# Token mixing of an RWKV layer: zero-padded 128-row passes for two of three rank-32 passes, and the decay mix in the gate's buffer

## Chip, core and metric

The kernel runs on one core of a Trainium2 chip. The metric is device time in microseconds (us), median of several runs.

## What is computed

Two layers follow each other: an RWKV block over 16 sequences of 100 tokens with 512 channels, and an attention block. The change touches only the token mixing at the front of the RWKV block, for each of five outputs j (decay w, k, v, r, gate g):

```python
xa = _ln(x, ln1_w, ln1_b)
sx = shifted(xa) - xa
t = tanh((xa + sx * maa_x) @ maa_w1).reshape(B, L, 5, 32)
m = einsum('blfd,fdc->blfc', t, maa_w2)        # five products of rank 32
xw = xa + sx * (maa_w + m[:, :, 0])            # and xk, xv, xr, xg in the same way
w = exp(-exp(time_decay + tanh(xw @ decay_w1) @ decay_w2))
r, k, v = xr @ Wr.T, xk @ Wk.T, xv @ Wv.T
g = silu(xg @ Wg.T)
...                                            # recurrence, norms, channel mixing, attention
```

## The kernel before

Channels lie on the 128 partitions (four tiles of channels, CT = 4), tokens along the free axis. The first phase runs over four groups of four sequences (GT = 400 tokens each): group 0, then a loop over groups 1 and 2, then group 3. Each engine has its own instruction list; semaphores order them.

In a group TensorE (PE) computes the ranks ("rank4": 128 rows for j = 0 to 3, "rank1": 32 rows for j = 4), ScalarE takes the tanh. Products that need full precision are made by `exact`: each operand is split into a high part (rounded to fp32r) and a low part (the rest), and three passes add into one PSUM bank: high x high, low weights x high, high weights x low. The mix stage is 20 tiles, in the order MIX_ORDER = [1, 2, 3, 4, 0] of j, four channel tiles each, three passes a tile: 60 passes of 32 rows x 400 columns. The rank-32 weights of j = 0 to 3 lie one under the other in the 128 rows of `mix2a`, and `mix_t4` holds the four tanh results in the same rows; a pass reads only rows 32j to 32j + 31. j = 4 has its own 32-row tensors `mix2b` and `mix_t1`.

PE's results go round five banks (`ra`): a tile claims its bank when the tile five places ahead of it has been evicted. VectorE evicts each tile (L1704) into `mixed1` to `mixed4`, or for j = 0 into `mixed_w`; after the third, fourth and fifth j it forms low parts (`low_mixed`, L1691). GpSimd adds the normed input to each j's four tiles (L1574), ScalarE makes the high parts (L1244). PE goes on with the projections k, v, (decay rank), r, (decay), g, 48 passes of 128 rows for each of k, v, r, g. ScalarE evicts them into `rec_out` (k, v, r, w, g), and uses `mixed_w` once more for the inner exponential of the decay. SyncE stores the five parts of `rec_out` (`rec_stored` counts them, 80 a group). In group 0 ScalarE and VectorE also split the projection weights in between (L1241, L1709). Ahead of group 0 the weights `mix2a` and `mix2b` are split (L1273 on ScalarE, L1724 on VectorE).

After the four groups comes the recurrence, which reads the stored tensors.

Of the kernel before, what the change touches and what calls it, by code (L numbers as in the profile page):

```python
# [29 lines left out]
P = 128  # L30
# [129 lines left out]
def rwkv_perceiver(nc, xT, ctxT, mask, edgeT, s0T, vecs, w_mix1, w_mix2, w_dec1, w_dec2, w_kvrg,  # L160
                   w_off, w_q, w_kv, w_out, w_mlp1, w_mlp2, heads, heads_sum, heads_back, out):
    with ExitStack() as ctx:
# [23 lines left out]
        def tile_ct(name, words=GT, dt=F32):  # L186
            return sb(name, [P, CT, words], dt)
# [1 line left out]

        w_kvrg_s = [mem.split(f"w_{n}", [P, CT, C]) for n in "kvrg"]  # L190
        mix1 = sb("mix1", [P, CT, MIX * MIXR])
        mix2a_s = mem.split("mix2a", [P, C])
        mix2b_s = mem.split("mix2b", [MIXR, C])
        dec1 = sb("dec1", [P, CT, DECR])
        dec2 = sb("dec2", [DECR, C])
# [3 lines left out]
        ext = sb("ext", [P, CT, GB, LEN + 1])  # L199
        edge_sb = sb("edge_sb", [P, CT, GB])  # L200
        mixed_s = [mem.split(f"mixed{j}", [P, CT, GT]) for j in range(1, MIX)]
        mixed_w = tile_ct("mixed_w")
        rec_out = sb("rec_out", [P, MIX, CT, GT])
        k_sb, v_sb, r_sb, w_sb, g_sb = (rec_out[:, n] for n in range(MIX))
        mix_t1_s = mem.split("mix_t1", [MIXR, GT])
        mix_t4_s = mem.split("mix_t4", [P, GT])
        mem.at(mem.word - GT)
# [152 lines left out]
            eng.wait_ge(weights_in[n].sem, weights_due[phase, n])  # L360

        kvrg_hi, kvrg_lo = sig("kvrg_hi", 4), sig("kvrg_lo", 4)
        consts_set = sig("consts_set", 5)
        x_in = sig("x_in")
        mean_full, var_full = sig("mean_full"), sig("var_full")
        centred_ready = sig("centred_ready")
# [5 lines left out]
        shift_ready = sig("shift_ready")  # L372
        mixx_ready = sig("mixx_ready", CT)
        mix_rank, mix_t_hi, mix_t_lo = (sig(n, 2) for n in ("mix_rank", "mix_t_hi", "mix_t_lo"))
        mix2_hi, mix2_lo = sig("mix2_hi", 2), sig("mix2_lo", 2)
        mix_scaled = sig("mix_scaled", MIX * CT)
        mixed_ready = sig("mixed_ready", MIX)
        mixed_hi = sig("mixed_hi", MIX - 1)
# [117 lines left out]
        def rows(w):  # L496
            return w.rearrange("(c p) n -> p c n", p=P)

        loads = [
            (vec, vecs), (mix1, rows(w_mix1)), (mix2a_s[2], w_mix2[0:P, :]), (mix2b_s[2], w_mix2[P:MIX * MIXR, :]),  # L500
            (dec1, rows(w_dec1)), (dec2, w_dec2), (heads_sb, heads), (heads_sum_sb, heads_sum), (heads_back_sb, heads_back),
        ]
        ALL_LOADED = 16 * len(loads)
# [249 lines left out]
        def _(pe):  # L753
# [30 lines left out]
            def projections(g, first, last_group):  # L784

                pe.wait_ge(mixx_ready.sem, mixx_ready.at(g))
                for key, lo, hi in (("rank4", 0, P), ("rank1", P, MIX * MIXR)):
                    ps = ra.claim(pe, g, key)
                    for kt in range(CT):
                        last = mm(ps[0:hi - lo, 0:GT], mix1[:, kt, lo:hi], scratch[:, kt, :], start=kt == 0, stop=kt == CT - 1)  # L790
                    ra.filled(last, key)
                if first:
                    pe.wait_ge(mix2_lo.sem, mix2_lo.per)
                pe.wait_ge(mix_t_lo.sem, mix_t_lo.at(g))
                for j in MIX_ORDER:
                    rows_j = slice(MIXR * (j % 4), MIXR * (j % 4) + MIXR)
                    w, t = (mix2a_s, mix_t4_s) if j < 4 else (mix2b_s, mix_t1_s)
                    for ct in range(CT):
                        ps = ra.claim(pe, g, ("mix", j, ct))
                        cols = slice(ct * P, (ct + 1) * P)  # L800
                        ra.filled(exact(ps[:, 0:GT], (w[0][rows_j, cols], w[1][rows_j, cols]), (t[0][rows_j, :], t[1][rows_j, :]), True, True),
                                  ("mix", j, ct))
                for n, name in enumerate("kvrg"):
                    if first:
                        pe.wait_ge(kvrg_lo.sem, n + 1)
                    pe.wait_ge(mixed_lo.sem, mixed_lo.at(g, n + 1))
                    if n == 2:

                        pe.wait_ge(mixed_ready.sem, mixed_ready.at(g))
                        ps = ra.claim(pe, g, "dec1")  # L810
                        for kt in range(CT):
                            last = mm(ps[0:DECR, 0:GT], dec1[:, kt, :], mixed_w[:, kt, :], start=kt == 0, stop=kt == CT - 1)
                        ra.filled(last, "dec1")
                        if not last_group:
                            var_1(g + 1)
                    if n == 3:
                        pe.wait_ge(dec_rank.sem, dec_rank.at(g))
                        for ct in range(CT):
                            ps = ra.claim(pe, g, ("dec2", ct))
# [380 lines left out]
        def _(act):  # L1200
# [28 lines left out]
            def projections(g, first, last_group):  # L1229
                ps = ra.take(act, g, "rank4")  # L1230
                af(mix_t4_s[2], ps[:, 0:GT], ACT.Tanh).then_inc(mix_rank.sem, 1)
                ps = ra.take(act, g, "rank1")
                af(mix_t1_s[2], ps[0:MIXR, 0:GT], ACT.Tanh).then_inc(mix_rank.sem, 1)
                for n, t in enumerate((mix_t4_s, mix_t1_s)):
                    act.wait_ge(mix_rank.sem, mix_rank.at(g, n + 1))
                    af(t[0], t[2], ACT.Copy).then_inc(mix_t_hi.sem, 1)
                for n in range(MIX - 1):
                    if first:

                        await_weights(act, "kvrg", n)  # L1240
                        af(w_kvrg_s[n][0], w_kvrg_s[n][2], ACT.Copy).then_inc(kvrg_hi.sem, 1)  # L1241

                    act.wait_ge(mixed_ready.sem, mixed_ready.at(g, n + 1))
                    af(mixed_s[n][0], mixed_s[n][2], ACT.Copy).then_inc(mixed_hi.sem, 1)  # L1244

                act.wait_ge(rec_stored.sem, 80 * g)
                evict(g, "k", k_sb, ACT.Copy, k_ready)
                if not last_group:
                    square_1(g + 1)
                evict(g, "v", v_sb, ACT.Copy, v_ready)  # L1250
                ps = ra.take(act, g, "dec1")
                af(dec_t, ps[0:DECR, 0:GT], ACT.Tanh).then_inc(dec_rank.sem, 1)
                if not last_group:
                    std_1(g + 1)
                evict(g, "r", r_sb, ACT.Copy, r_ready)
                if not last_group:
                    affine_1(g + 1)

                for ct in range(CT):
                    ps = ra.take(act, g, ("dec2", ct))  # L1260
                    af(mixed_w[:, ct, :], ps[:, 0:GT], ACT.Exp, bias=vcol("time_decay", ct)).then_inc(dec_exp.sem, 1)
                for ct in range(CT):
                    act.wait_ge(dec_exp.sem, dec_exp.at(g, ct + 1))
                    af(by_seq(w_sb[:, ct, :])[:, :, 1:LEN], by_seq(mixed_w[:, ct, :])[:, :, 0:LEN - 1],
                       ACT.Exp, scale=-1.0).then_inc(w_ready.sem, 1)
                evict(g, "g", g_sb, ACT.Silu, g_ready)

            square_1(0)
            std_1(0)
            act.wait_ge(loaded.sem, ALL_LOADED)  # L1270
            affine_1(0)
            for w in (mix2a_s, mix2b_s):
                af(w[0], w[2], ACT.Copy).then_inc(mix2_hi.sem, 1)  # L1273
            projections(0, True, False)
            with act.Fori(1, GROUPS - 1) as g:
                projections(g, False, False)
# [380 lines left out]
        def _(dve):  # L1657
# [3 lines left out]
            v.memset(eps[:, 1:2], RMS_EPS).then_inc(consts_set.sem, 1)  # L1661
            v.memset(one, 1.0).then_inc(consts_set.sem, 1)
            v.memset(rec_out[:, 3], 0.0).then_inc(consts_set.sem, 1)

            def token_shift(dst, src, done):
                v.tensor_tensor(dst.rearrange("p c (b l) -> p c b l", b=GB), src[:, :, :, 0:LEN], src[:, :, :, 1:LEN + 1], ALU.subtract).then_inc(done.sem, 1)
# [26 lines left out]
            def projections(g, first, last_group):  # L1693
# [3 lines left out]
                for n, j in enumerate(MIX_ORDER):  # L1697
                    dst = mixed_s[n][2] if n < MIX - 1 else mixed_w
                    if n == MIX - 1:

                        dve.wait_ge(w_ready.sem, w_ready.at(g, 0))
                    for ct in range(CT):
                        ps = ra.take(dve, g, ("mix", j, ct))
                        v.scalar_tensor_tensor(dst[:, ct, :], ps[:, 0:GT], vcol(VECS[5 + j], ct), shift[:, ct, :],  # L1704
                                               ALU.add, ALU.mult).then_inc(mix_scaled.sem, 1)
                    if first and n < MIX - 1:
                        w = w_kvrg_s[n]
                        dve.wait_ge(kvrg_hi.sem, n + 1)
                        v.tensor_tensor(w[1], w[2], w[0].bitcast(F32), ALU.subtract).then_inc(kvrg_lo.sem, 1)  # L1709
                    if n >= 2:  # L1710
                        low_mixed(g, n - 2)
# [7 lines left out]
            i = VECS.index("q_b") * CT  # L1719
            v.tensor_scalar(q_bias, vec[:, i:i + CT], -1.0 / AD, None, ALU.mult).then_inc(qb_ready.sem, 1)  # L1720
            norm_1(0)
            for n, w in enumerate((mix2a_s, mix2b_s)):
                dve.wait_ge(mix2_hi.sem, n + 1)
                v.tensor_tensor(w[1], w[2], w[0].bitcast(F32), ALU.subtract).then_inc(mix2_lo.sem, 1)  # L1724
            projections(0, True, False)
            with dve.Fori(1, GROUPS - 1) as g:
                projections(g, False, False)
# [351 lines left out]
```

## Time and profile before

| | |
|---|---|
| median of 3 runs | 1777.49 us (1775.96 to 1783.83) |
| profiled execution | 1779.4 us, span 1777.6 us |
| TensorE busy | 1578.1 us (89%) |
| VectorE busy | 1040.6 us (59%) |
| ScalarE, GpSimd busy | 706.9 us (40%), 507.3 us (29%) |
| mean granted TensorE clock | 0.928 |

The profile is of one execution. The span runs from the first to the last instruction. PE stands for TensorE's matmuls, PEld for its weight loads, DVE for VectorE, ACT for ScalarE, POOL for GpSimd, SPq for SyncE's queue. The granted clock is a share of 2.4 GHz, so 0.50 is 1.2 GHz. A matmul's recorded duration includes its way through the array, so passes that follow each other overlap in the records; the distance between starts is the rate. "<-" in brackets names what ended an idle time.

### The profile page before, as it was taken

What the parts mean: (1) busy time and instruction counts of PE and PEld (TensorE: products, weight loads), DVE (VectorE), ACT (ScalarE), POOL (GpSimd) and SP (SyncE); (2) the same over time, 40 slices, a digit from 0 to 9 for tenths busy, and PEclk for the clock granted to TensorE, in tenths of its full rate; (3) what the DMA queues carried; (4) which work ended last, traced back from release to release, by engine and by line L of the source; (5) the groups of instructions that cost most, each with busy time, mean ns of one, the idle gap of its engine ahead of it and who ended that gap; (6) DMA issues with size and microseconds to landing.
All of it is one profiled execution on the core that took longest, in us unless ns stands there. A gap on an engine that the chain in (4) does not pass through costs nothing.

```text
span 1777.6 us, 25989 instructions
## 1 busy us (share of the span) xinstructions
PE 1578.1 (89%) x10096; PEld 1263.9 (71%) x10096; DVE 1040.6 (59%) x1788; ACT 706.9 (40%) x1486; POOL 507.3 (29%) x243
## 2 busy tenths in 40 slices
PE   4799999589888989889898879999999879999998
PEld 2678788467566656567777776676766658898998
DVE  3625545389878989656556536887788534222221
ACT  3343442323222333324424336878777523121211
POOL 0504314298767878600000011101000001111111
PEclk7697898889999999889998889999999889999999
DMA  4021210899998988611211215445334520202010
GB/s 165 19 93 38 74 64 28 255 269 277 282 279 265 272 266 268 199 60 54 93 56 38 82 52 170 123 120 119 101 104 108 215 79 1 74 1 74 0 37 19
DMA packets 133472, 217.53 MB, mean 122 GB/s; under 512 B 27120, under 2 KB 97392, under 8 KB 133360
## 3 DMA queue, kind: packets, MB, share of 16 engines
q1 hardware_dynamic: 113408, 162.88, 29.0%
q10 hardware_dynamic: 19952, 53.11, 10.5%
q8 instruction: 75, 1.23, 0.3%
q14 instruction: 37, 0.30, 0.1%
HBM read 159.08 MB, written 56.89 MB: 121 GB/s over the span
## 4 chain that ended last, share of the span: by engine, by line
PE 67%; DMA 12%; DVE 8%; issue 6%; ACT 4%; POOL 2%; SPq 0%; ACTq 0%; DVEq 0%; POOLq 0%
PE ps_all L759 17%; PE ps_all L761 15%; PE ps_all L760 15%; DMA ctx_raw<-ctxT 6%; PE ps_all L1070 3%; PE ps_all L1059 3%; DMA k_mid<-k_out 3%; PE ps_all L1145 3%; PE ps_all L1086 2%; DVE masked_s L1903 2%; PE ps_all L846 1%; PE ps_all L790 1%; DMA lat_raw<-x_mid 1%; DMA res_in<-x_mid 1%; POOL mixed_raw L1574 1%
## 5 line engine op out<-in xcount | busy, mean ns | idle before, releaser
L1617 POOL TENSOR_TENSOR ring<-ring,rec_in 128x1600 f32<-128x1600 f32 x64 | 232.1, 3628 | 73.0 <-DVE ring L1754 73.0
L1754 DVE TENSOR_TENSOR_SCAN ring<-rec_in,ps_all 128x400 f32<-128x400 f32 x256 | 238.7, 974 | 8.5
L1475 ACT ACTIVATE probs<-masked_s,row_min 100x472 f32<-100x472 f32 x256 | 174.3, 682 | 59.8 <-DVE row_min L1903 58.6
L1903 DVE CUSTOM_DVE_ANT_0 masked_s<-ps_all,mask_r 100x472 f32<-100x472 f32 x256 | 155.4, 645 | 61.4 <-PE ps_all L1059 61.4
L1744 DVE TENSOR_TENSOR ps_all<-ps_all,values 128x792 f32<-128x792 f32 x128 | 124.6, 973 | 70.6 <-ACT ps_all L1293 65.9
L1653 POOL TENSOR_TENSOR hid_hi<-hid,one 128x400 fp32r<-128x400 f32 x64 | 54.7, 854 | 354.1 <-ACT hid L1544 354.1
L1971 DVE TENSOR_TENSOR hid_lo<-hid,hid_hi 128x400 fp32r<-128x400 f32 x64 | 36.8, 575 | 200.2 <-POOL hid_hi L1653 200.2
L1544 ACT ACTIVATE hid<-ps_all,vec 128x400 f32<-128x400 f32 x64 | 38.1, 596 | 258.0 <-PE ps_all L761 258.0
L1574 POOL TENSOR_TENSOR mixed_raw<-mixed_raw,ext 128x1600 f32<-128x1600 f32 x16 | 67.7, 4264 | 205.9 <-DVE mixed_raw L1704 205.9
L1070 PE MATMUL ps_all<-heads_sb,probs 100*124 100x100 f32 x1024 | 111.8, 252 | 8.2 <-ACT pT L1481 5.8
L759 PE MATMUL ps_all<-ctx_hi,w_ck_hi 128*128 128x364 f32 x256 | 92.3, 360 | 29.7 <-ACT k_out L1324 22.5
L1070 PEld LDWEIGHTS ps_all<-heads_sb,probs 100*124 100x124 f32 x1024 | 96.9, 139 | 22.6 <-issue 12.4
L759 PE MATMUL ps_all<-mid_hi,w_hi 128*128 128x400 f32 x256 | 90.4, 353 | 12.0 <-DVE mid_lo L1962 9.3
L1624 POOL TENSOR_TENSOR kk_raw<-kk_raw 128x400 f32<-128x400 f32 x16 | 14.2, 898 | 278.4 <-ACT kk_raw L1402 278.4
L759 PE MATMUL ps_all<-w_cv_hi,ctx_hi 128*124 128x512 f32 (+1 forms) x192 | 85.0, 443 | 9.1 <-ACT v_out L1332 9.1
L759 PEld LDWEIGHTS ps_all<-ctx_hi,w_ck_hi 128*128 128x128 f32 x256 | 51.5, 201 | 52.6 <-ACT k_out L1324 32.3
L760 PE MATMUL ps_all<-mid_hi,w_lo 128*128 128x400 f32 x256 | 88.9, 347 | 0.0
L761 PE MATMUL ps_all<-mid_lo,w_hi 128*128 128x400 f32 x256 | 88.6, 346 | 0.0
L760 PE MATMUL ps_all<-ctx_hi,w_ck_lo 128*128 128x364 f32 x256 | 88.2, 345 | 0.0
L761 PE MATMUL ps_all<-ctx_lo,w_ck_hi 128*128 128x364 f32 x256 | 88.1, 344 | 0.0
L760 PE MATMUL ps_all<-hid_hi,w_lo 128*128 128x400 f32 x256 | 88.0, 344 | 0.0
L761 PE MATMUL ps_all<-hid_lo,w_hi 128*128 128x400 f32 x256 | 87.9, 343 | 0.0
(279 smaller groups left out, 3992.2 us busy)
## 6 DMA issues: line engine op xcount, KB each, us to landing
values<-rec_mid ACTq DMA_DIRECT2D x126, 400.0 KB, 7.0
rec_mid<-rec_out SPq DMA_DIRECT2D x16, 800.0 KB, 3.6
rec_in<-rec_mid SPq DMA_DIRECT2D x16, 800.0 KB, 7.9
v_mid<-v_out SPq DMA_DIRECT2D x48, 248.0 KB
val_sb<-v_mid SPq DMA_DIRECT2D x16, 744.0 KB
k_mid<-k_out SPq DMA_DIRECT2D x64, 182.0 KB, 8.0
key_sb<-k_mid SPq DMA_DIRECT2D x16, 728.0 KB, 5.6
ctx_raw<-ctxT SPq DMA_DIRECT2D x16, 722.0 KB, 16.3
```

The lines of the kernel that those rows point to most:

```text
L759: mm(ps, weights[0], moving[0], start=first, stop=False)
L760: mm(ps, weights[1], moving[0], start=False, stop=False)
L761: return mm(ps, weights[0], moving[1], start=False, stop=last)
L1059: last = mm(bank[a][0:LEN, 0:KEYS], q_sb[s % 2][rows_a, m, :], key_sb[s % 2][rows_a, m, :], start=True, stop=True)
L1070: done = nc.tensor.transpose(bank[4 + a % 2][0:KT_W, k * LEN:(k + 1) * LEN], src[0:LEN, k * KT_W:(k + 1) * KT_W], ident[0:LEN, 0:LEN])
L1475: af(probs[M % 2 * 4 + a][0:LEN, 0:KEYS], masked_s[a][0:LEN, :], ACT.Exp, bias=row_min[0:LEN, M % 2, a:a + 1], scale=-1.0, accum_out=row_s ...
L1574: tt(m, m, ext[:, :, :, 1:LEN + 1], ALU.add).then_inc(mixed_ready.sem, 1)
L1617: tt(ring[U % RING], ring[U % RING], spread(rec_in[T % CT][:, 2, :], 1, 4), ALU.mult).then_inc(weighed.sem, 1)
L1653: tt(hid_hi[f % 4], hid[f % 4], one.broadcast_to([P, GT]), ALU.mult).then_inc(hid_hi_set.sem, 1)
L1744: v.tensor_tensor(product, spread(by_seq(bank[5][:, 0:GT])[:, :, 0:LEN - 1], 1, 2), values[n].rearrange("p j (b l) -> p j b l", b=GB)[:, : ...
L1754: last = v.tensor_tensor_scan(ring[U % RING][:, i, :], w, bank[i][:, 0:GT], 0.0, ALU.mult, ALU.add)
L1903: v.tensor_tensor_reduce(masked_s[a][0:LEN, :], bank[a][0:LEN, 0:KEYS], mask_r[s % 2][0:LEN, :], 1.0, MASKED, ALU.add, ALU.min, accum_out= ...
```

## The change

The weights of j = 0 to 3 are laid out a second time: `mix2a_blocks` has four blocks of 128 x 512, block j zero except for rows 32j to 32j + 31, which hold the high part. Of the three passes of a tile with j below 4, the one with the low weights stays at 32 rows, and the two with high weights take all 128 rows of block j against all 128 rows of `mix_t4`; the other rows meet zeros. j = 4 stays as it was. The blocks are set to zero by four copies of a zeroed buffer at the start; the high and low parts are made by four instructions each in place of one.

`mixed_w` is no longer a buffer: the name now means the gate's part of `rec_out`. So VectorE waits for the stores of the group before (`rec_stored`) ahead of the decay mix, and ScalarE waits for its own decay exponentials ahead of the gate's evictions.

```diff
-        mix2a_s = mem.split("mix2a", [P, C])
+        mix2a_raw, mix2a_lo = sb("mix2a_raw", [P, C]), sb("mix2a_lo", [P, C], F32R)
+        mix2a_blocks = sb("mix2a_blocks", [P, MIX - 1, C], F32R)
...
-        mixed_w = tile_ct("mixed_w")
         rec_out = sb("rec_out", [P, MIX, CT, GT])
         k_sb, v_sb, r_sb, w_sb, g_sb = (rec_out[:, n] for n in range(MIX))
+        mixed_w = g_sb
...
                 for j in MIX_ORDER:
                     rows_j = slice(MIXR * (j % 4), MIXR * (j % 4) + MIXR)
-                    w, t = (mix2a_s, mix_t4_s) if j < 4 else (mix2b_s, mix_t1_s)
                     for ct in range(CT):
                         ps = ra.claim(pe, g, ("mix", j, ct))
                         cols = slice(ct * P, (ct + 1) * P)
-                        ra.filled(exact(ps[:, 0:GT], (w[0][rows_j, cols], w[1][rows_j, cols]), (t[0][rows_j, :], t[1][rows_j, :]), True, True),
-                                  ("mix", j, ct))
+                        if j < 4:
+                            mm(ps[:, 0:GT], mix2a_lo[rows_j, cols], mix_t4_s[0][rows_j, :], start=True, stop=False)
+                            mm(ps[:, 0:GT], mix2a_blocks[:, j, cols], mix_t4_s[0], start=False, stop=False)
+                            last = mm(ps[:, 0:GT], mix2a_blocks[:, j, cols], mix_t4_s[1], start=False, stop=True)
+                        else:
+                            last = exact(ps[:, 0:GT], (mix2b_s[0][:, cols], mix2b_s[1][:, cols]), mix_t1_s[0:2], True, True)
+                        ra.filled(last, ("mix", j, ct))
...
+                act.wait_ge(w_ready.sem, w_ready.at(g))
                 evict(g, "g", g_sb, ACT.Silu, g_ready)
...
-            for w in (mix2a_s, mix2b_s):
-                af(w[0], w[2], ACT.Copy).then_inc(mix2_hi.sem, 1)
+            for j in range(MIX - 1):
+                rows_j = slice(MIXR * j, MIXR * j + MIXR)
+                af(mix2a_blocks[rows_j, j, :], mix2a_raw[rows_j, :], ACT.Copy).then_inc(mix2_hi.sem, 1)
+            af(mix2b_s[0], mix2b_s[2], ACT.Copy).then_inc(mix2_hi.sem, 1)
...
+            dve.wait_ge(consts_set.sem, 5)
+            for j in range(MIX - 1):
+                v.tensor_copy(mix2a_blocks[:, j, :], rec_out[:, 3, 0:2, 0:C // 2]).then_inc(consts_set.sem, 1)
...
                         dve.wait_ge(w_ready.sem, w_ready.at(g, 0))
+                        dve.wait_ge(rec_stored.sem, 80 * g)
...
-            for n, w in enumerate((mix2a_s, mix2b_s)):
-                dve.wait_ge(mix2_hi.sem, n + 1)
-                v.tensor_tensor(w[1], w[2], w[0].bitcast(F32), ALU.subtract).then_inc(mix2_lo.sem, 1)
+            for j in range(MIX - 1):
+                rows_j = slice(MIXR * j, MIXR * j + MIXR)
+                dve.wait_ge(mix2_hi.sem, j + 1)
+                v.tensor_tensor(mix2a_lo[rows_j, :], mix2a_raw[rows_j, :], mix2a_blocks[rows_j, j, :].bitcast(F32), ALU.subtract).then_inc(mix2_lo.sem, 1)
+            dve.wait_ge(mix2_hi.sem, MIX)
+            v.tensor_tensor(mix2b_s[1], mix2b_s[2], mix2b_s[0].bitcast(F32), ALU.subtract).then_inc(mix2_lo.sem, 1)
```

## Rows read from the trace of the kernel before

**Rows 1.** Page: share of the chain that ended last by engine; granted clock by 40 slices (tenths).
```profile
PE 67%; DMA 12%; DVE 8%; issue 6%; ACT 4%; POOL 2%; SPq 0%; ACTq 0%; DVEq 0%; POOLq 0%
...
PEclk7697898889999999889998889999999889999999
```

**Rows 2.** Windows of group 2's mix stage: length, busy us (instructions) per engine, PEclk, DMA share, GB/s.
```profile
203.36:206.77 3.41, 2.55 (x17) 2.54 (x18) 2.51 (x6) 0.15 (x1) 0.00 (x0) 1.00 0.00 0
206.77:210.18 3.41, 3.41 (x16) 3.34 (x15) 3.04 (x7) 0.00 (x0) 2.76 (x1) 0.50 0.00 0
...
220.42:223.84 3.42, 3.42 (x12) 3.39 (x11) 3.42 (x6) 0.10 (x1) 3.42 (x2) 0.50 0.00 0
223.84:227.25 3.41, 3.41 (x20) 3.41 (x19) 3.41 (x2) 2.34 (x3) 3.41 (x1) 1.00 0.00 0
```

**Rows 3.** Timeline of PE at the stage's start, group 2, then group 1: start us, us.
```profile
204.22 0.45 PE L759 MATMUL ps_all<-mix_t_hi,mix2a_hi 32*128 32x400 f32 x1 [2.09 <-DVE mix_t_lo L1696]
...
130.24 0.44 PE L759 MATMUL ps_all<-mix_t_hi,mix2a_hi 32*128 32x400 f32 x1 [2.09 <-DVE mix_t_lo L1696]
...
146.31 0.70 PE L759 MATMUL ps_all<-mixed_hi,w_k_hi 128*128 128x400 f32 x1
```

**Rows 4.** Timeline of PE, group 2: from 32-row to 128-row passes at half clock.
```profile
219.11 0.53 PE L761 MATMUL ps_all<-mix_t_lo,mix2a_hi 32*128 32x400 f32 x1
219.57 0.70 PE L759 MATMUL ps_all<-mixed_hi,w_k_hi 128*128 128x400 f32 x1
220.07 0.54 PE L760 MATMUL ps_all<-mixed_hi,w_k_lo 128*128 128x400 f32 x1
```

**Rows 5.** Timeline of PE: from 128 rows to 64 and back at full clock.
```profile
183.50 0.34 PE L761 MATMUL ps_all<-mixed_lo,w_r_hi 128*128 128x400 f32 x1
183.77 0.60 PE L820 MATMUL ps_all<-dec_t,dec 64*128 64x400 f32 x1
...
185.89 0.83 PE L820 MATMUL ps_all<-dec_t,dec 64*128 64x400 f32 x2
186.65 0.45 PE L759 MATMUL ps_all<-mixed_hi,w_g_hi 128*128 128x400 f32 x1
186.94 0.34 PE L760 MATMUL ps_all<-mixed_hi,w_g_lo 128*128 128x400 f32 x1
187.12 0.35 PE L761 MATMUL ps_all<-mixed_lo,w_g_hi 128*128 128x400 f32 x1
```

**Rows 6.** Timeline of PE, group 2: two tiles' passes side by side, then one tile's.
```profile
211.33 0.53 PE L760 MATMUL ps_all<-mix_t_hi,mix2a_lo 32*128 32x400 f32 x1
211.51 0.53 PE L761 MATMUL ps_all<-mix_t_lo,mix2b_hi 32*128 32x400 f32 x1
...
211.84 0.53 PE L759 MATMUL ps_all<-mix_t_hi,mix2b_hi 32*128 32x400 f32 x1
```

**Rows 7.** Timeline of VectorE (DVE), group 2: the first low part.
```profile
212.79 2.89 DVE L1691 TENSOR_TENSOR mixed_lo<-mixed_raw,mixed_hi 128x1600 fp32r<-128x1600 f32 x1
```

**Rows 8.** Timeline of VectorE, group 0: eviction of the fourth tile.
```profile
45.41 0.63 DVE L1704 SCALAR_TENSOR_TENSOR mixed_raw<-ps_all,vec,shift 128x400 f32<-128x400 f32 x1 [0.37 <-PE ps_all L761]
```

**Rows 9.** Timeline of the start of the program, all engines.
```profile
1.31 1.39 DVE L1663 MEMSET rec_out<- 128x1600 f32 x1 [0.28 <-issue]
...
5.79 4.41 PE L775 MATMUL ps_all<-xa,mean_ones 128*128 128x400 f32 x8 [5.79 <-DMA edge_sb<-edgeT]
...
27.63 0.61 ACT L1273 ACTIVATE mix2a_hi<-mix2a_raw 128x512 fp32r<-128x512 f32 x1
...
31.80 0.69 DVE L1724 TENSOR_TENSOR mix2a_lo<-mix2a_raw,mix2a_hi 128x512 fp32r<-128x512 f32 x1
...
40.74 1.05 DVE L1696 TENSOR_TENSOR mix_t_lo<-mix_t_raw,mix_t_hi 128x400 fp32r<-128x400 f32 x2 [7.67 <-ACT mix_t_hi L1236]
```

**Rows 10.** The store of the gate: its issue in group 1, and all its times to landing.
```profile
196.42 0.37 SPq L518 DMA_DIRECT2D g_mid<-rec_out  x1
...
DMA to landing us min/median/max: 3.6/4.6/7.0
```

More of the change, by code:

```diff
@@ L362, in rwkv_perceiver @@
         kvrg_hi, kvrg_lo = sig("kvrg_hi", 4), sig("kvrg_lo", 4)
-        consts_set = sig("consts_set", 5)
+        consts_set = sig("consts_set", 5 + MIX - 1)
         x_in = sig("x_in")
@@ L374, in rwkv_perceiver @@
         mix_rank, mix_t_hi, mix_t_lo = (sig(n, 2) for n in ("mix_rank", "mix_t_hi", "mix_t_lo"))
-        mix2_hi, mix2_lo = sig("mix2_hi", 2), sig("mix2_lo", 2)
+        mix2_hi, mix2_lo = sig("mix2_hi", MIX), sig("mix2_lo", MIX)
         mix_scaled = sig("mix_scaled", MIX * CT)
@@ L499, in rwkv_perceiver @@
         loads = [
-            (vec, vecs), (mix1, rows(w_mix1)), (mix2a_s[2], w_mix2[0:P, :]), (mix2b_s[2], w_mix2[P:MIX * MIXR, :]),
+            (vec, vecs), (mix1, rows(w_mix1)), (mix2a_raw, w_mix2[0:P, :]), (mix2b_s[2], w_mix2[P:MIX * MIXR, :]),
             (dec1, rows(w_dec1)), (dec2, w_dec2), (heads_sb, heads), (heads_sum_sb, heads_sum), (heads_back_sb, heads_back),
```

## Prediction

> **What bounds the kernel now.** I first read the chain that ended last and the clock line of the page [rows 1]. TensorE (PE) carries 67% of the chain and its clock is full in most slices, with dips. So PE's time counts nearly everywhere, and a change that touches PE in the first phase (four groups, up to about 330 us) moves the end by what it moves there: what follows is the recurrence, which starts from the stored projections. Means by line can't say why the edited passes are slow, so I cut the mix stage of group 2 (204.22 us to 219.57 us, 60 passes) into stretches [rows 2]. While PE is busy without a gap (3.41 of 3.41 us), the granted clock is 0.50, that is 1.2 GHz; it fell 2.6 us after the first pass, behind an idle 2.09 us [rows 3], and came back only after full-row passes of the k projection had run gap-free. The passes then start 0.33 us apart instead of the 0.18 us at 2.4 GHz. That is what could be won: 32-row passes do not bring the clock back, full-row passes do.
>
> **Prices of a pass.** Starts, not durations, give the price, since passes overlap. At 2.4 GHz passes of one shape follow each other at 0.18 us (186.94 against 187.12 is the pattern of all projections). At 1.2 GHz it is 0.33 us: 211.84 less 211.51 [rows 6]. What the edit adds is a change of tile shape between passes: 32 rows, then 128, 128, then 32 again. The trace has such changes. From 128 rows to 64, the next pass starts 0.27 us after the last instead of 0.18, and from 64 back to 128, 0.43 after a pass that takes 0.34 (186.65 less 186.22, the second of the two merged passes at 185.89, which are 0.33 apart); the pass behind it starts 0.29 after it instead of 0.18 (186.94 less 186.65), because its weights could not be loaded ahead [rows 5]. So a change of shape costs 0.09 + 0.11 = 0.20 us at 2.4 GHz. At 1.2 GHz the change from 32 to 128 rows is there itself: 0.46 and 0.50 instead of twice 0.333, so 0.29 us [rows 4]. The way from 128 to 32 rows at 1.2 GHz is not in the trace; at full clock both directions cost the same, so I take 0.29, with bounds of 0 (wholly covered) and 0.5 (the 0.29 and one more wait of 0.2 as at full clock).
>
> These rows agree with a rule of the Trainium skill (TensorEngine Tiling (Array Packing), Key Properties): changing the tiling mode, not merely the tile, drains the engine. It speaks against this change; the Trainium skill gives the rule and the rows give the 0.20 and 0.29 us. If the rule did not hold for passes that add into one bank, each change would cost 0, which is the second rival.
>
> **The mix stage, part by part.** Of each group's 20 tiles, 16 (j below 4) now run as one 32-row pass and two 128-row passes, the 4 of j = 4 stay at 32 rows. A new tile costs, with both changes, 3 x 0.18 + 2 x 0.20 = 0.95 us at 2.4 GHz and 3 x 0.333 + 2 x 0.29 = 1.59 us at 1.2 GHz. An old one was 0.55 or 1.00 us, and less where two tiles in different rows ran side by side, as at each change of j from 1 to 2, to 3 and to 4: there passes of two tiles start 0.17 us apart at 1.2 GHz [rows 6]. Full-row passes leave no free rows beside them, so that goes too; it is in the sum because I compare with the measured length.
>
> Which clock? The stage begins as before, behind the same idle 2.09 us, which the change does not touch, so I let the clock fall after 2.6 us again. Once down, full-row passes without a gap (12 of them between 220.42 and 223.84) ran at 0.50 for that whole stretch before it was 1.00 [rows 2]. The new stream is emptier: of 1.59 us only 1.0 us streams data, a third of it over 32 rows. I take it to stay at 1.2 GHz for the stage. Group 2 then reads: 2.6 us at full clock make 2.75 of the 12 tiles ahead of j = 4; the other 9.25 take 14.7 us; j = 4 takes 4.0 + 0.3; the last four tiles, the first without a change at its front, 1.3 + 3 x 1.59 = 6.1. Sum 27.7 us, against 15.35 now (219.57 less 204.22): +12.3 us. Group 1 has 16.07 us now, 130.24 to 146.31 [rows 3], and the moment at which the clock falls may move: with 2.6 us of full clock the same steps give +11.6, with none 29.4 us, +13.3; I take +12.3 for it and for group 3, which is alike. Three groups: +37 us.
>
> Does something else swallow it? VectorE would: it evicts a tile in 0.6 us and reaches the first low part at 212.79 [rows 7], while PE would hand it the twelfth tile at about 222. So VectorE and GpSimd wait for PE, and the next bank is always free. The k projection begins 12 us later; v, r and g are dense behind it, so nothing gives the time back. The k projection's own slow beginning, 4.3 us here (219.57 to 223.84), stays.
>
> **Group 0** is bound by a chain of other engines (weights split by ScalarE and VectorE, GpSimd's additions). That chain starts when the fourth tile is evicted, at 45.41 us [rows 8]. The new fourth tile is full after about 0.95 + 3 x 1.59 us less the last change, 2.3 us later. Behind that the chain has slack of its own here and there; I take +2.0, bounds 0.2 (full clock) and 3.3 (the second set of four tiles late as well).
>
> **The rest costs nothing, with its cover named.** Four copies of 128 x 512 at the start: no such copy is in the trace; between 0 and the 0.69 us of the subtraction of that size, so at most 2.8 us behind the memset that ends at 2.70 us. PE waits for them, but its first pass is at 5.79 us for a DMA, so they end just ahead [rows 9]; cover gone, they would cost 2.8. Four ScalarE copies for one add at most 3 x 0.61 = 1.8 us, and four VectorE subtractions for one 3 x 0.69 = 2.1 us; VectorE is idle 7.67 us just behind, until 40.74, and ScalarE waits for PE in that time [rows 9]; without it, 2.1 us once. VectorE's new wait for the store of the gate's buffer: behind it are queued the four evictions of the decay mix, two low parts, and PE's banks. The store of group 1 is issued at 196.42 and lands within 7.0 us [rows 10]; the evictions come at 220 or later, so 17 us of cover. ScalarE's wait before the gate's evictions is on its own earlier exponentials: 0 to 0.2 us per group, and the PE passes of the gate run ahead; I take 0. No DMA is added or moved.
>
> **Sum.** 3 x 12.3 + 2.0 = 39 us. The profiled execution took 1779.4 us in all and spans 1777.6; with 39 it is 1818.4. It lies 1.9 us above the median of 1777.49, so I give 1816.5 us, 2.2% slower.
>
> **Rivals.** (a) The clock stays full through the mix stage, since two passes of three now fill the rows. In its favour: rows show full-row passes are what lifts the clock. Against: the idle 2.09 us ahead is still there and every tile has holes. Then twelve tiles take 11.3 us, j = 4 2.4, the last four 3.6, 17.3 in all, and the k projection saves the 2.0 us it now loses (4.3 us, of which (0.33 - 0.18)/0.33 = 0.46 are lost); VectorE's low part in between holds PE's banks for about 1 us. Per group 17.3 + 1 - 15.35 - 2.0 = +0.9, in all +3: 1781 us, no change by measurement (0.5%, 9 us, is about what can be told apart here). The Trainium skill (TensorE: Matmul & The Clock Gate, Part 1) has the clock rise with how busy the engine has been. The rows qualify that: at 206.77 it was busy throughout and had 0.50. By that rule of the Trainium skill, read plainly, the stage's clock would have been full all along.
>
> (b) The other side: a change of shape costs nothing here, because the three passes add into one bank and are queued ahead. Then with a full clock a tile takes 0.55 us, VectorE's 0.56 us binds (an eviction of 0.63 us [rows 8] less what two share), and the low part holds the banks: twelve evictions end at 211.9, the first low part at 215.2, four evictions at 217.4, the second low part at 220.1, and the second k tile gets its bank at 220.6; three k tiles of 2.18 us end at 227.2, against about 230.3 now (48 passes from 219.57, 4.3 us of them at 0.33), -3.1 us per group, and group 0 gains 1 to 3: -11 us, 1767 us. It decides only if a change costs under about 0.1 us and the clock holds; [rows 4, 5] speak against it.
>
> (c) A mix: the clock holds in one or two of the three groups, by the moment at which it would have fallen. Each such group takes 11.4 off: 1794 or 1805 us.
>
> (d) Half the price: the drain is paid but the weights load ahead (0.13 us per change at 1.2 GHz, 0.46 less 0.33). A tile is 1.26 us, the stage about 23, +7.3 per group, in all +24: 1801 us.
>
> **Chances.** Forecast 0.55, (a) 0.11, (b) 0.14, (c) 0.13, (d) 0.07. Slower by over 0.5% holds the forecast, (c) and (d): 0.75; within 0.5%: 0.11; faster: 0.14. The forecast's own range is 1808 to 1825: 1.2 us either way per group from the moment the clock falls, and the bounds of group 0; the 0.5 us bound would put more on it (13 changes of that direction x 0.2 x 3 = 8 us). The range leaves out (b) and a little above: 1778 to 1824.
>
> **What would show it.** Right: starts inside a tile of 0.63, 0.50 and 0.46 us at 1.2 GHz; clock 0.50 from 1 to 3 us after each first pass until the k projection; k projections beginning 28 us behind the first pass; VectorE waiting for PE in the stage. Wrong: starts of 0.33 or 0.18 throughout the tile (no drain), a clock of 1.00 in the stage (rival a or b), or a new wait of VectorE on the store.

## The result and the profile after

The changed kernel takes 1819.2 us (median of 4 runs, 1818.4 to 1823.4), beside 1780.7 us for the kernel before on the same chip (4 runs, 1776.0 to 1785.4). The ratio is 1.0224, with a 95% interval of 1.0195 to 1.0253: 2.2% slower. The profiled execution took 1823.4 us and spans 1821.6 us, 44.0 more than the profiled one before.

I read the profile after in the order in which I read the one before. The page first, its chain by engine and its clock line, against [rows 1].

```profile
PE 67%; DMA 11%; DVE 10%; issue 6%; ACT 4%; POOL 2%; SPq 1%; ACTq 0%; DVEq 0%; POOLq 0%
...
PEclk7696978879999999979989988999999879999999
```

PE still has 67% of the chain, and the clock line is a little lower in the first slices. The page can't say more; stretches of group 2's mix stage can. This is the windows view after, with the columns of [rows 2]; the stage runs from 219.71 to 248.81 us.

```profile
219.71:223.13 3.42, 3.42 (x7) 1.74 (x7) 1.02 (x2) 0.00 (x0) 0.00 (x0) 0.56 0.00 0
223.13:226.55 3.42, 3.42 (x8) 1.67 (x7) 1.50 (x3) 0.00 (x0) 0.00 (x0) 0.50 0.00 0
226.55:248.81 22.26, 22.26 (x47) 13.14 (x48) 13.09 (x18) 4.61 (x3) 16.03 (x4) 0.50 0.00 0
248.81:250.80 1.99, 1.99 (x7) 1.97 (x6) 1.75 (x2) 1.54 (x1) 1.29 (x2) 0.50 0.00 0
250.80:254.20 3.40, 3.40 (x20) 3.39 (x20) 3.40 (x2) 0.50 (x1) 3.40 (x1) 0.99 0.00 0
```

The clock is at 0.50 from the first half microsecond to the end of the stage, and for 2.0 us of the k projection. Eight passes fit into 3.42 us where sixteen did before. PE is shown busy all the time, since the wait at a change of shape lies inside the records (0.70 us for a pass at a change, 0.54 us for the others, in the timeline below): only the count of instructions betrays it. The weight loads do show it: PEld is busy for half of the time, where it was busy for nearly all. Now the timeline of PE in the same stage: its first passes, one tile with the start of the next, and the turn to the k projection.

```profile
219.71 0.45 PE L802 MATMUL ps_all<-mix_t_hi,mix2a_lo 32*128 32x400 f32 x1 [2.09 <-DVE mix_t_lo L1707]
220.08 0.70 PE L803 MATMUL ps_all<-mix_t_hi,mix2a_blocks 128*128 128x400 f32 x1
220.58 0.54 PE L804 MATMUL ps_all<-mix_t_lo,mix2a_blocks 128*128 128x400 f32 x1
...
232.19 0.70 PE L802 MATMUL ps_all<-mix_t_hi,mix2a_lo 32*128 32x400 f32 x1
232.82 0.70 PE L803 MATMUL ps_all<-mix_t_hi,mix2a_blocks 128*128 128x400 f32 x1
233.32 0.54 PE L804 MATMUL ps_all<-mix_t_lo,mix2a_blocks 128*128 128x400 f32 x1
233.79 0.70 PE L802 MATMUL ps_all<-mix_t_hi,mix2a_lo 32*128 32x400 f32 x1
...
248.81 0.54 PE L760 MATMUL ps_all<-mixed_hi,w_k_hi 128*128 128x400 f32 x1
```

From start to start a tile takes 0.63 (32 to 128 rows), 0.50 (128 to 128) and 0.47 us (128 back to 32): 1.60 us. The idle time ahead of the stage is the same 2.09 us as in [rows 3]. VectorE waits for PE now, in the same stage:

```profile
230.71 0.64 DVE L1716 SCALAR_TENSOR_TENSOR mixed_raw<-ps_all,vec,shift 128x400 f32<-128x400 f32 x1 [0.96 <-PE ps_all L804]
232.30 0.64 DVE L1716 SCALAR_TENSOR_TENSOR mixed_raw<-ps_all,vec,shift 128x400 f32<-128x400 f32 x1 [0.96 <-PE ps_all L804]
...
239.23 1.81 DVE L1702 TENSOR_TENSOR mixed_lo<-mixed_raw,mixed_hi 128x1600 fp32r<-128x1600 f32 x1
```

It evicts a tile every 1.59 us and idles 0.96 us ahead of each; the first low part, at 212.79 in [rows 7], begins 19.5 us behind the stage's start instead of 8.6.

Stage by stage, from the timelines of PE, in us (a stage runs from the start of the first mixing pass to the start of the first pass of the k projection, the k projection from there to the start of its last pass):

| group | stage before | stage after | k projection before | k projection after |
|---|---|---|---|---|
| 0 | 25.2 | 32.4 | 16.5 | 11.1 |
| 1 | 16.07 | 29.17 | 11.3 | 9.4 |
| 2 | 15.35 | 29.10 | 10.6 | 9.5 |
| 3 | 15.85 | 28.99 | 10.0 | 9.6 |

The recurrence's first scan moves from 338.8 to 379.8 us, +40.9. From first mixing pass to first mixing pass, group 1 takes 11.2 us more and group 2 12.7; group 3, to its end, 12.8; the remaining 4.3 had already arisen when group 1's stage began, 2.6 of them ahead of the first mixing pass of all (44.53 against 41.89 us). The rest of the program, unchanged, was 3.1 us longer in this execution. In the profiled executions of the ten kernels of this document that rest lies between 1433.4 and 1444.9 us, so 3.1 us there can't be put down to the change. By the medians the whole difference is 38.6 us.

### The profile page after: what moved, and what is told of

It is laid out like the page before. It is cut to its first block, busy times and chain, and to the rows that moved or that the text cites. A ratio compares the mean times of both kernels' runs of the same rounds, so it can differ in the third digit from the quotient of the medians.

```text
span 1821.6 us, 26005 instructions
## 1 busy us (share of the span) xinstructions
PE 1631.2 (90%) x10096; PEld 1270.3 (70%) x10096; DVE 1049.8 (58%) x1795; ACT 709.5 (39%) x1489; POOL 505.7 (28%) x243
## 4 chain that ended last, share of the span: by engine, by line
PE 67%; DMA 11%; DVE 10%; issue 6%; ACT 4%; POOL 2%; SPq 1%; ACTq 0%; DVEq 0%; POOLq 0%
PE ps_all L760 15%; PE ps_all L761 14%; PE ps_all L762 14%; DMA ctx_raw<-ctxT 7%; PE ps_all L1075 3%; PE ps_all L1064 3%; PE ps_all L1150 3%; DMA k_mid<-k_out 2%; PE ps_all L1091 2%; PE ps_all L803 2%; DVE masked_s L1918 2%; PE ps_all L802 2%; DVE ring L1769 1%; DVE ps_all L1759 1%; PE ps_all L791 1%
## 5 line engine op out<-in xcount | busy, mean ns | idle before, releaser
L760 PE MATMUL ps_all<-ctx_hi,w_ck_hi 128*128 128x364 f32 x256 | 93.5, 365 | 28.4 <-ACT k_out L1332 22.8
L1075 PEld LDWEIGHTS ps_all<-heads_sb,probs 100*124 100x124 f32 x1024 | 96.9, 139 | 22.1 <-issue 11.1
```

What stands on the lines that cost most here:

```text
L760: mm(ps, weights[0], moving[0], start=first, stop=False)
L1075: done = nc.tensor.transpose(bank[4 + a % 2][0:KT_W, k * LEN:(k + 1) * LEN], src[0:LEN, k * KT_W:(k + 1) * KT_W], ident[0:LEN, 0:LEN])
```

## Experiments

My theory was that changes of tile shape, paid at half clock, are the whole loss. Two rivals remained: that something else in the edit cost part of it, and that the cost lies in the clock and not in the changes. All ratios below are to the kernel before; its medians beside the experiments were 1780.1 to 1780.4 us in 19 to 35 runs.

**e1: the shape alone undone.** The same buffers, copies and waits, but all passes read 32 rows.

```diff
-mm(ps[:, 0:GT], mix2a_blocks[:, j, cols], mix_t4_s[0], start=False, stop=False)
-last = mm(ps[:, 0:GT], mix2a_blocks[:, j, cols], mix_t4_s[1], start=False, stop=True)
+mm(ps[:, 0:GT], mix2a_blocks[rows_j, j, cols], mix_t4_s[0][rows_j, :], start=False, stop=False)
+last = mm(ps[:, 0:GT], mix2a_blocks[rows_j, j, cols], mix_t4_s[1][rows_j, :], start=False, stop=True)
```

> The changed kernel with all three passes of a tile back at 32 rows (the same blocks, read in rows 32j to 32j + 31 only); the buffers, copies, splits and both new waits stay as in the changed kernel. Theory (changes of tile shape cost 0.3 us each at half clock, the rest is hidden): as before, 1777 to 1783 us; starts inside a tile 0.33 us apart at half clock. Rival (the new waits or the gate's buffer cost the time): 1800 to 1819 us.

Measured: 1777.9 us (10 runs), ratio 0.9994 (0.9976 to 1.0012). The stages of groups 1 to 3 take 16.3, 15.3 and 16.0 us. So the zeroed blocks, the extra copies at the start, the gate's buffer and both new waits cost nothing that can be measured (the interval leaves room for 2 us). The loss is in the rows that the passes read.

**e2: about half as many changes.** In every second tile the two full-row passes come first, so that tiles meet with equal shapes: 17 changes of shape a group, the turn to the k projection included. The changed kernel has 31; the expectation counts 30.

```diff
-mm(ps[:, 0:GT], mix2a_lo[rows_j, cols], mix_t4_s[0][rows_j, :], start=True, stop=False)
-mm(ps[:, 0:GT], mix2a_blocks[:, j, cols], mix_t4_s[0], start=False, stop=False)
-last = mm(ps[:, 0:GT], mix2a_blocks[:, j, cols], mix_t4_s[1], start=False, stop=True)
+low = (mix2a_lo[rows_j, cols], mix_t4_s[0][rows_j, :])
+high = [(mix2a_blocks[:, j, cols], mix_t4_s[n]) for n in range(2)]
+passes = [low] + high if ct % 2 == 0 else high + [low]
+for n, (w, t) in enumerate(passes):
+    last = mm(ps[:, 0:GT], w, t, start=n == 0, stop=n == 2)
```

> The changed kernel with every second tile's passes in the order 128, 128, 32 rows instead of 32, 128, 128, so that neighbours meet in the same shape: 17 changes of shape a group instead of 30, the same passes. Theory (each change costs 0.29 us at half clock): 13 x 0.29 = 3.8 us less a group, some more where two 32-row passes of different rows meet; three groups and a part of group 0: 12 to 18 us below the changed kernel, 1801 to 1807 us. Rival (what costs is the half clock under full-row passes, or the number of 32-row passes): no difference, 1817 to 1822 us.

Measured: 1794.1 us (4 runs), ratio 1.0079 (1.0053 to 1.0105), less than I expected. The stages take 18.0, 22.7 and 23.3 us, not 29. The windows of group 1 show why group 1 gained so much:

```profile
134.70:138.20 3.50, 3.50 (x11) 2.22 (x10) 2.21 (x4) 0.00 (x0) 0.91 (x1) 0.51 0.02 5
138.20:145.00 6.80, 6.80 (x33) 5.02 (x33) 5.87 (x8) 2.41 (x2) 6.61 (x3) 1.00 0.00 0
145.00:152.20 7.20, 6.77 (x17) 4.49 (x17) 7.20 (x10) 2.21 (x2) 7.20 (x2) 0.50 0.00 0
```

The clock fell, came back inside the stage at 138.2 us, and fell again at 145.0, behind the 32-row tiles of j = 4. So a stream with fewer changes can get the clock back, and group 1 is 11.2 us shorter. In groups 2 and 3 the clock fell 1.9 and 1.0 us behind the first pass and stayed down for the rest of the stage. There 14 changes fewer, at 0.30 us, are 4.2 of the 6.4 and 5.7 us that the stages lost; the later fall of the clock (it fell 0.4 and 0.5 us behind the first pass in the changed kernel) and low passes of two j side by side may be the rest, which is not shown. The expectation was linear in the number of changes and held the clock fixed, and that was wrong.

This stream also shows the price of each direction by itself, since its low passes come in pairs. Group 2, timeline of PE at half clock:

```profile
213.25 0.54 PE L806 MATMUL ps_all<-mix_t_lo,mix2a_blocks 128*128 128x400 f32 x1
213.71 0.70 PE L806 MATMUL ps_all<-mix_t_hi,mix2a_lo 32*128 32x400 f32 x1
...
214.21 0.53 PE L806 MATMUL ps_all<-mix_t_hi,mix2a_lo 32*128 32x400 f32 x1
214.67 0.70 PE L806 MATMUL ps_all<-mix_t_hi,mix2a_blocks 128*128 128x400 f32 x1
215.17 0.54 PE L806 MATMUL ps_all<-mix_t_lo,mix2a_blocks 128*128 128x400 f32 x1
```

From 128 to 32 rows the starts are 0.46 and then 0.50 us apart, from 32 to 128 rows 0.46 and 0.50 again. Either way a change costs 0.13 us at its own pass and 0.17 at the pass behind it. In the changed kernel the low pass stands alone, so the 0.17 of the first change and the 0.13 of the second fall on the same pass: 0.33 + 0.30 = 0.63.

**e3: no change of shape before j = 4.** The first pass of the 16 tiles reads the full-row high weights too. It leaves out the pass of the low weights and adds high by high twice; as work for PE it is a full-row pass of the same length.

```diff
-mm(ps[:, 0:GT], mix2a_lo[rows_j, cols], mix_t4_s[0][rows_j, :], start=True, stop=False)
+mm(ps[:, 0:GT], mix2a_blocks[:, j, cols], mix_t4_s[0], start=True, stop=False)
```

> The changed kernel with the first pass of a tile (j below 4) on the 128-row high block too, so that no tile changes shape inside; it leaves the low part of the weights out of the result. Theory: starts 0.18 us apart at full clock and 0.33 at half; full-row passes without a gap bring the clock back within the stage, as the k projection does, so the stage takes about 12 to 16 us and the time is 1765 to 1778 us. Rival (128-row passes over zero rows are themselves slow, or keep the clock down): starts of 0.33 to the end of the stage, 1790 us or more.

Measured: 1774.9 us (10 runs), ratio 0.9972 (0.9953 to 0.9991). Group 2's stage runs from 202.35 to 218.3 us; timeline of PE, then its windows:

```profile
204.29 0.54 PE L802 MATMUL ps_all<-mix_t_hi,mix2a_blocks 128*128 128x400 f32 x1
204.62 0.54 PE L803 MATMUL ps_all<-mix_t_hi,mix2a_blocks 128*128 128x400 f32 x1
204.96 0.54 PE L804 MATMUL ps_all<-mix_t_lo,mix2a_blocks 128*128 128x400 f32 x1
```

```profile
203.80:207.20 3.40, 3.40 (x12) 3.37 (x11) 2.48 (x5) 0.00 (x0) 0.95 (x1) 0.51 0.00 0
207.20:214.10 6.90, 6.58 (x34) 5.73 (x33) 6.62 (x8) 2.74 (x2) 6.90 (x3) 0.99 0.00 0
214.10:220.90 6.80, 5.75 (x17) 5.75 (x18) 6.80 (x9) 1.88 (x2) 6.80 (x2) 0.50 0.00 0
```

With one shape the starts are 0.33 us apart at half clock: 0.99 or 1.00 us for a tile instead of 1.60. The difference, 0.6 us, is two changes at 0.3. The passes without a gap also lift the clock again, at 207.2 us. But the stage is no shorter than before (15.0, 16.0 and 16.5 us): VectorE is busy for 6.62 of 6.90 and 6.80 of 6.80 us. By the medians 5.5 us are gained; the k projection (9.6, 9.7 and 9.2 us), which runs with more of the clock, has 3.4 us of it.

**e4, e5 and e6: is it the idle time ahead that makes the clock fall?** Eight matmuls of the constant with itself, 128 columns each, into an unused bank, fill the 2.09 us in which PE waits for VectorE's split: in e3 (e4, which keeps e3's doubled pass), in the changed kernel (e5) and in the kernel before (e6).

```diff
                     ra.filled(last, key)
+                for n in range(8):
+                    mm(bank[5][:, 0:P], mean_ones, mean_ones, start=True, stop=True)
                 if first:
```

> As the kernel with full rows throughout (low part of the weights left out), with eight matmuls of 128 x 128 x 128 of constants into an unused bank in the idle 2.1 us ahead of the stage. Theory (the idle ahead is what lets the clock fall in that kernel): the clock stays 1.00 from the filler to the end of the k projection, the stage is bound by VectorE's evictions and its low part, 1762 to 1772 us, and 2 to 10 us under the kernel without filler. Rival (zero rows keep the clock down): clock 0.50 within the stage.

> The changed kernel, with eight matmuls of 128 x 128 x 128 of constants into an unused bank in the idle 2.1 us ahead of the stage; nothing else. Theory 1 (the idle ahead lets the clock fall, and the alternating stream is full enough to hold it once it is there): clock 1.00 until the 32-row tiles of j = 4, the stage 18 to 22 us instead of 29, 1785 to 1800 us. Theory 2 (the alternating stream lets the clock fall by itself, at 0.95 us a tile with two thirds of the passes on full rows): clock 0.50 a few us into the stage, about 27 us, 1812 to 1820 us.

> The kernel before, with the same filler in the idle 2.1 us. Theory (32-row passes without a gap let the clock fall whatever stands ahead of them): clock 0.50 within 7 us of the stage's start, 1774 to 1781 us. Rival (only the idle made it fall): clock 1.00 through the stage, the k projection at full clock from its start, about 1765 us.

Measured: e4 1770.2 us (4 runs), ratio 0.9939 (0.9916 to 0.9962); e5 1798.1 us (10 runs, 1785.5 to 1806.9), 1.0092 (1.0064 to 1.0121); e6 1776.9 us (10 runs), 0.9985 (0.9963 to 1.0008). The windows of group 2, e4, then e5, then e6, the last window of each reaching into j = 4 or the k projection:

```profile
203.00:210.40 7.40, 6.65 (x35) 5.79 (x33) 6.73 (x9) 2.35 (x2) 7.40 (x3) 1.00 0.00 0
210.40:217.30 6.90, 5.46 (x16) 5.41 (x17) 6.90 (x9) 2.26 (x2) 6.90 (x2) 0.51 0.00 0
```

```profile
203.40:221.90 18.50, 18.39 (x75) 10.91 (x73) 11.71 (x18) 4.43 (x5) 9.60 (x3) 1.00 0.09 32
221.90:228.70 6.80, 6.80 (x18) 5.18 (x17) 6.80 (x8) 1.59 (x2) 6.80 (x3) 0.50 0.00 0
```

```profile
203.40:207.10 3.70, 3.70 (x29) 3.51 (x26) 3.70 (x8) 0.00 (x0) 2.50 (x1) 1.00 0.00 0
207.10:220.80 13.70, 12.05 (x36) 10.84 (x35) 13.03 (x15) 4.61 (x3) 13.70 (x4) 0.50 0.00 0
```

Three streams, three answers. Full-row passes (e4) keep the full clock through their first twelve tiles and the tiles of j = 4. It fell 10.4 to 10.9 us behind the stage's start, in group 2 at 210.4 us: behind the 32-row tiles of j = 4, and while PE stood idle for VectorE:

```profile
211.84 0.70 PE L804 MATMUL ps_all<-mix_t_hi,mix2a_blocks 128*128 128x400 f32 x1 [2.19 <-DVE mixed_raw L1718]
```

My theory for e4, a full clock to the end of the k projection, missed this; the run does not show which of the two took the clock. The changed kernel's alternation (e5) starts at full clock and keeps it in groups 1 and 2 until 15.0 us behind the first pass, past j = 4, but in group 3 for 8.1 us only, with PE busy throughout and nothing idle ahead. So it can lose the clock by itself too. Its stages take 18.4, 18.5 and 23.6 us, the last because of that fall, at 290.1 us. The 32-row passes of the kernel before (e6) lose it with PE busy for 3.70 of 3.70 us and no gap ahead: there the filling doesn't help, and the stages stay at 15.3 us. A tile of e5 at full clock, from the timeline of PE:

```profile
211.57 0.45 PE L804 MATMUL ps_all<-mix_t_hi,mix2a_lo 32*128 32x400 f32 x1
211.95 0.45 PE L805 MATMUL ps_all<-mix_t_hi,mix2a_blocks 128*128 128x400 f32 x1
212.24 0.34 PE L806 MATMUL ps_all<-mix_t_lo,mix2a_blocks 128*128 128x400 f32 x1
212.51 0.45 PE L804 MATMUL ps_all<-mix_t_hi,mix2a_lo 32*128 32x400 f32 x1
```

It is 0.38, 0.29 and 0.27 us, 0.94 in all. So of the loss of 38.6 us about 21 hang on the clock (1819.2 less 1798.1) and about 18 are left. In the profiled execution 12.3 us had arisen at the first scan: 1.5 ahead of group 1, 1.2 and 2.6 in the two groups that held the clock for 15 us, 7.1 in the one that lost it early. Another 6.2 lie behind the first scan, in the unchanged rest. The spread of e5 may be of the same make: its two fastest executions, 1785.5 and 1786.0 us, had a mean clock of 0.942 and 0.945, its slowest four, from 1800.7 us on, 0.929 to 0.931. Of these executions there is no trace that would show the stage.

**e7 and e8: full rows everywhere, with the result kept.** The low weights get zero-padded blocks too, in bf16 to fit the memory, and multiply a bf16 copy of the high part; j = 4's operands are padded with zero rows. e8 adds the fillers.

```diff
-mix2a_raw, mix2a_lo = sb("mix2a_raw", [P, C]), sb("mix2a_lo", [P, C], F32R)
+mix2a_lo = nc.alloc_sbuf_tensor_at("mix2a_lo", [P, MIX - 1, C], BF16, offset=MEM_AT + 4 * mem.word)[:, :, :]
...
-mix2b_s = mem.split("mix2b", [MIXR, C])
+mix2b_s = mem.split("mix2b", [P, C])
...
-mix_t1_s = mem.split("mix_t1", [MIXR, GT])
+mix_t1_s = mem.split("mix_t1", [P, GT])
...
-mm(ps[:, 0:GT], mix2a_lo[rows_j, cols], mix_t4_s[0][rows_j, :], start=True, stop=False)
+mm(ps[:, 0:GT], mix2a_lo[:, j, cols], mix_t16, start=True, stop=False)
...
+act.wait_ge(mix_t_hi.sem, mix_t_hi.at(g, 1))
+af(mix_t16, mix_t4_s[0].bitcast(F32), ACT.Copy).then_inc(mix_t_hi.sem, 1)
```

> All passes of the stage on 128 rows and the result whole: the low part of the weights is kept in bf16 in four zero-padded blocks, multiplied by a bf16 copy of the tanh result; j = 4 has its operands padded with zero rows. The raw weights lie in the buffer of k until it is used. No change of shape between the first tile and the k projection. Theory: like the kernel with full rows in which the low part was left out, less the half clock around j = 4: 1765 to 1773 us. Rival (bf16 passes next to fp32r ones cost a drain, or the extra copy delays the stage): 1776 us or more.

> The same with the filler in the idle 2.1 us ahead of the stage. Theory: clock 1.00 from the ranks to the end of the k projection in the three later groups, the stage bound by VectorE at 15 us, each k projection 8.7 us: 1762 to 1768 us, below both kernels. Rival (VectorE's binding leaves gaps in which the clock falls): 1768 to 1774 us.

Measured: e7 1776.3 us (12 runs), ratio 0.9977 (0.9958 to 0.9996); e8 1769.4 us (12 runs), ratio 0.9946 (0.9923 to 0.9969). Both medians lie above what I expected and inside what their rivals gave. e8 is still under both kernels: 0.5% under the one before, 2.7% under the changed one.

For e7 the rival's first reason, a price for bf16 passes beside fp32r ones, does not show. Group 2, at half clock:

```profile
202.52 0.56 PE L810 MATMUL ps_all<-mix_t,mix2a_lo 128*128 128x400 bf16 x1
202.61 0.80 PE L811 MATMUL ps_all<-mix_t_hi,mix2a_blocks 128*128 128x400 f32 x1
203.21 0.54 PE L812 MATMUL ps_all<-mix_t_lo,mix2a_blocks 128*128 128x400 f32 x1
203.54 0.56 PE L810 MATMUL ps_all<-mix_t,mix2a_lo 128*128 128x400 bf16 x1
```

A tile takes 1.02 us, the price of three passes without a change. The second reason, the extra copy, is small: the idle time ahead of the stage is 2.27, 2.28 and 2.09 us. The stages take 14.0, 15.5 and 15.6 us, and in each PE waits 2.2 us or more for VectorE. The clock did not do the same in all groups either, as windows of groups 1 and 2 show:

```profile
129.50:142.70 13.20, 10.62 (x59) 7.91 (x59) 11.79 (x17) 3.08 (x2) 10.09 (x3) 1.00 0.01 1
...
200.10:204.20 4.10, 4.10 (x14) 2.92 (x15) 2.32 (x4) 0.00 (x0) 0.00 (x0) 0.58 0.00 0
```

Behind nearly the same idle time it held for 13.2 us in group 1 and fell after 0.7 us in groups 2 and 3.

For e8 the rival's reason, gaps made by VectorE in which the clock falls, is what the trace has. Its windows of group 2 and, from the timeline of VectorE, what binds now:

```profile
198.00:212.20 14.20, 11.41 (x68) 8.86 (x67) 11.58 (x17) 4.86 (x6) 8.84 (x3) 1.00 0.02 4
212.20:215.60 3.40, 3.31 (x10) 2.64 (x11) 3.40 (x5) 0.71 (x1) 3.40 (x2) 0.50 0.00 0
```

```profile
201.01 6.65 DVE L1738 SCALAR_TENSOR_TENSOR mixed_raw<-ps_all,vec,shift 128x400 f32<-128x400 f32 x12 [0.97 <-PE ps_all L814]
208.31 3.37 DVE L1723 TENSOR_TENSOR mixed_lo<-mixed_raw,mixed_hi 128x1600 fp32r<-128x1600 f32 x1 [0.66 <-ACT mixed_hi L1264]
211.61 2.25 DVE L1738 SCALAR_TENSOR_TENSOR mixed_raw<-ps_all,vec,shift 128x400 f32<-128x400 f32 x4
213.78 2.76 DVE L1723 TENSOR_TENSOR mixed_lo<-mixed_raw,mixed_hi 128x1600 fp32r<-128x1600 f32 x1
```

With the full clock PE does the first twelve tiles as fast as VectorE takes them, 6.65 us for twelve. Then it stands still while VectorE makes low parts of 3.37 and 2.76 us and the banks are full, and the clock may fall once more, here at 212.2 us, at the end of this wait of PE:

```profile
212.29 0.51 PE L812 MATMUL ps_all<-mix_t,mix2a_lo 128*128 128x400 bf16 x1 [2.58 <-DVE mixed_raw L1738]
```

The stages take 13.6, 15.0 and 14.0 us. Against the kernel before the clean form, fillers included, wins 0.3 to 2.4 us a stage, and 2 to 4 us with the k projection behind it, because VectorE is the next bound; the alternation loses 11 to 13.

## Why the prediction was right, and where its steps missed

The forecast was 1816.5 us; 1819.2 was measured, inside the range and inside the forecast's own range of 1808 to 1825. That the medians agree this closely is in part luck: in the profiled executions the difference is 44.0 us where the sum had 39, since group 0 and the unchanged rest added 2.3 and 3.1 us that no term has, and two misses in the later groups cancel. Step by step:

- **The price of a change.** 0.29 us at 1.2 GHz and 0.20 at 2.4, from [rows 4, 5]. Measured: a tile of 1.60 us less three starts of 0.333 is 0.60, so 0.30 each; at full clock 0.94 less 0.54, so 0.20 each. Sixty passes at 0.333 and 31 changes at 0.30 are 29.3 us, and the stages take 29.0 to 29.2. So the changes are 9.3 of the 13 to 14 us that a stage grows; the other 4 to 5 are what the stage before had below its own sixty passes at 0.333 (15.35 to 16.07 against 20.0), by a full clock at its start and by tiles side by side. The theory that the changes are the whole loss holds only with these two in it. The rows on 64-row passes carried over to 32 rows. The way from 128 to 32 rows, which no row of before showed at half clock, costs what the way back costs, as I had taken it: 0.13 and 0.17 us each, by the rows of e2. (The bound on that direction counts 13 changes a group; there are 15, so it should have been 9 us and not 8.) The rule of the Trainium skill (TensorEngine Tiling (Array Packing), Key Properties), that switching the mode drains the engine, agrees with these starts, also where the passes add into one bank. Rivals (b) and (d) fall with it, and (c) falls since the clock was at 0.50 in all three groups.
- **Clock down through the stage.** Right, but the moment of its fall was off. I let it fall 2.6 us behind the first pass, as in group 2 before (1.4 and 1.7 us in groups 1 and 3); it was at 0.50 within 0.2 to 0.5 us in groups 1 to 3. That makes the stages 29.0 to 29.2 us instead of 27.7, and their increases 13.1, 13.8 and 13.1 instead of 12.3 us. I had worked out 29.4 us for a stage without any full clock and 28.4 for group 1, and chose the other end. What sets this moment no run settled: behind 2.1 to 2.3 us of idle time it was 1.0, 1.5 and 0.9 us in e3, and in e7 13.2, 0.7 and 0.7 us.
- **"The k projection's own slow beginning, 4.3 us here, stays."** This step failed. The clock is back 2.0 us behind the first k pass (1.8 in group 1), and the k projection is 1.9, 1.1 and 0.4 us shorter. So something is given back at the stage's end. The two misses have opposite signs: the three groups cost 11.2, 12.7 and 12.8 us, 36.7 in all, where the sum had 37. That this term came out so near is luck.
- **Group 0.** +2.0 with bounds of 0.2 and 3.3; the delay at group 1's first pass is 4.3 us, above the bound. But 2.6 of it were there when the first mixing pass began, most of it from PE's two unchanged stretches for the means at the program's start (5.67 and 5.70 us where they took 4.41 and 4.93). With the same code ahead, the first mixing pass begins at 42.81 us in e1 and 42.32 in e3, so this part varies without the passes of the stage. Within the group 1.7 us are left, inside the bounds.
- **The rest costs nothing.** Shown by e1 for the sum. The rows of the start after, on VectorE, with the instruction behind the edit's work:

```profile
2.75 1.43 DVE L1674 CAST mix2a_blocks<-rec_out 128x512 fp32r<-128x512 f32 x4
...
33.98 2.82 DVE L1737 TENSOR_TENSOR mix2a_lo<-mix2a_raw,mix2a_blocks 32x512 fp32r<-32x512 f32 x4
...
43.38 1.05 DVE L1707 TENSOR_TENSOR mix_t_lo<-mix_t_raw,mix_t_hi 128x400 fp32r<-128x400 f32 x2 [5.88 <-ACT mix_t_hi L1241]
```

The four copies take 1.43 us, half of my bound, and end at 4.2 us, ahead of PE's first pass at 5.93. The split of the weights takes 2.1 us more, and the idle time behind it is shorter by 1.8: 5.88 instead of the 7.67 of [rows 9].

- **Rival (a), the clock stays full.** I gave it 0.11 and 18.3 us for a stage. It did not come about. e5, whose stream is that of the changed kernel, has two stages of 18.4 and 18.5 us, near that size, in part by luck: PE did not wait for VectorE's low part, for which I had put 1 us, and the last 3.4 and 3.5 us ran at half clock. My reason against it had two halves, the idle time ahead and the holes. e5 shows that the first counts: without the idle time the same holes kept the clock for 15 us in two groups. It shows the second too, for in group 3 the clock fell after 8.1 us. The Trainium skill (TensorE: Matmul & The Clock Gate, Part 1) lets the clock follow how busy the engine is. e6 goes against the busy share of the profile as the measure of that, with the clock falling while PE shows 3.70 of 3.70 us, and so does group 3 of e5 with 8.04 of 8.04; e2 and e3 agree with it in kind, since denser streams got the clock back.

The sentence "32-row passes do not bring the clock back, full-row passes do" holds in every stage at hand, and e6 adds to it: 32-row passes also lose it by themselves.

## What to carry to other kernels

Zero-padding a short contraction to all 128 rows costs nothing per pass here (starts 0.18 and 0.33 us apart at the two clocks, as for 32 rows) and lets the clock stay up or come back inside the stage, but only if every pass of the stream is padded: one short pass among three turns each tile into two changes of shape, and costs more (11 to 13 us a group) than the clean form with fillers wins (2 to 4 us). Price such an edit by starts of matmuls and not by busy time, since the wait at a change is shown as busy; count the passes in a window. And ask which engine binds once PE is fast: in this stage it was VectorE at once.

## What the runs showed of the hardware that I had not expected

- The same stream has two lives: the alternation of 32 and 128 rows ran for 15.0 us at full clock in groups 1 and 2 of e5 (stages of 18.5 us), and at half clock nearly from its start in the changed kernel (29.1 us). The edit between them fills 2.09 us of idle time ahead. In group 3 of e5 the clock lasted 8.1 us, so the filling helps but does not secure it. With the change as it is, eight matmuls in idle time are worth 21 us by the medians.
- A change between 128-row and 32-row passes costs the same in both directions, 0.30 us at 1.2 GHz, and it falls on two passes: 0.13 us on the first of the new shape, 0.17 on the one behind it (e2).
- 32-row passes without a gap and without idle time ahead lose the clock 3.7, 5.7 and 5.0 us behind the stage's start (groups 1 to 3 of e6), in group 2 at the end of 3.70 of 3.70 us busy. They are not alone in this: the alternation of e5 lost it in group 3 with 8.04 of 8.04 us busy.
- With 17 of 31 changes left (e2), the clock came back inside one stage of three, and the loss fell by 25 us, from 38.6 to 13.7.
